# Issuing the loads of x from ScalarE's queue in phase 1, and moving the last down turn and the last load of wp

### What is the reference?

```python
xn = _layernorm(x)
q, k, v = heads(xn @ Wq.T), heads(xn @ Wk.T), heads(xn @ Wv.T)     # 16 heads of 64
q, k = elu(q) + 1.0, elu(k) + 1.0
kv_state = einsum('bhnd,bhne->bhde', k, v); k_state = k.sum(axis=2)
attn = einsum('bhnd,bhde->bhne', q, kv_state) / maximum(einsum('bhnd,bhd->bhn', q, k_state), 1e-6)
local = xp[:, :-2] * conv_w[:, 0] + xp[:, 1:-1] * conv_w[:, 1] + xp[:, 2:] * conv_w[:, 2] + conv_b
s = (attn + local) @ Wp.T + bp
# fp4_linear quantizes both operands to an FP4 grid in blocks of 16, scale = max|.| / 6
h = silu(fp4_linear(xn, w_gate)) * fp4_linear(xn, w_up)            # 1024 -> 2816
out = x + s * silu(fp4_linear(h, w_down))                          # 2816 -> 1024
```

### Which lines change?

In phase 1 the loads of x from the seventh on (28 of them) are issued by ScalarE, at units 6, 7, 15 and 16 of each group but the last, in place of SyncE behind the turns of `xnb`; the norm that frees the slot stands one unit earlier on ScalarE. In phase 2 the last down turn, `turn_wd(20)`, goes from the second tile, behind the turn of the first tile's last segment of h, to the first tile, right behind `turn_wd(18)`. The last of the four loads of `wp` goes from the first tile to the second tile on GpSimd, behind the product of that tile's second segment of h.

```diff
--- before.py
+++ after.py
@@ -514,7 +514,7 @@
             load_w(2)
             load_x(4)
             load_x(5)
-            nload = 6
+            nload = NT + 2
             nw = 3
             for n in range(LEAD):
                 slot(n)
@@ -526,9 +526,6 @@
                 if g_ + 1 < NG:
                     if l in (6, 7, 15, 16):
                         turn_xn(4 * (g_ + 1) + (6, 7, 15, 16).index(l))
-                        if nload < NT + 2:
-                            load_x(nload)
-                            nload += 1
                     if l == 20:
                         store_xn(g_ + 1)
                 for n in unit_slots.get(u, []):
@@ -589,8 +586,6 @@
             for j in range(NT + 1):
                 if j:
                     turn_h(j - 1, 2)
-                if j == 1:
-                    turn_wd(20)
                 if j < NT:
                     load_loc(j)
                     turn_h(j, 0)
@@ -620,6 +615,7 @@
                     y.sig(e.dma_start_transpose(out=xam[:], in_=att[:]), s_tat)
                     if j == 0:
                         turn_wd(18)
+                        turn_wd(20)
                     q = CLEAD + 2 * j + 1
                     if q < NC:
                         store_loc(q)
@@ -979,6 +975,12 @@
                         sums(i0 + (0, 2, 9, 11).index(l))
                     if l in (5, 6, 14, 15):
                         norm(i0 + (5, 6, 14, 15).index(l))
+                    if l in (6, 7, 15, 16):
+
+                        k = 6 + 4 * g_ + (6, 7, 15, 16).index(l)
+                        t = (k + 1) if k < NT - 1 else k - (NT - 1)
+                        a.wait_ge(s_xn, k - 2 + 1)
+                        a.sig(e.dma_start(out=X[:, k % 3, :], in_=x_t[t]), s_x[k % 3])
                 elif l % 3 == 1:
                     conv_products(a, l // 3)
 
@@ -1134,6 +1136,8 @@
                         job_out(g, nx, D)
                     n = job_h(j, 1)
                     job_product(g, n, yv(n)[:], D)
+                    if j == 1:
+                        load_cols(wp, wpT_d, 768, 256, s_wp)
                     if CLEAD + 2 * j < NC:
                         conv_sums(g, CLEAD + 2 * j)
                     if j == 0:
@@ -1153,8 +1157,7 @@
                     n = job_h(j, 2)
                     job_product(g, n, yv(n)[:, 0:SEGS[2][1]], SEGS[2][1])
                     if j == 0:
-                        for k in (2, 3):
-                            load_cols(wp, wpT_d, 256 * k, 256, s_wp)
+                        load_cols(wp, wpT_d, 512, 256, s_wp)
                     if CLEAD + 2 * j + 1 < NC:
                         conv_sums(g, CLEAD + 2 * j + 1)
```

### Where does the old version spend its time?

The page is one execution under the profiler, slowest core; times in us unless marked ns, Lnnn a source line. Parts: engine busy times, 40 slices in busy tenths (PEclk is TensorE's granted clock), DMA queues, the critical chain, the costliest instruction groups (busy, mean ns, idle before and its releaser), DMA issues.

```text
span 1644.4 us, 26466 instructions; the slowest of 8 cores (1636.1 to 1644.4 us)
## 1 busy us (share of the span) xinstructions
PE 1470.0 (89%) x7488; PEld 692.3 (42%) x7488; DVE 1158.3 (70%) x1852; ACT 734.7 (45%) x1210; POOL 1003.2 (61%) x675
## 2 busy tenths in 40 slices
PE   1588888887877769999999999999999999999997
PEld 0233333333333324544454445444544454444443
DVE  1487877787884456777777777677777777777764
ACT  3356556656565524434443444334434443343221
POOL 3456655666665456766676667666765676566443
PEclk9799998999999989999999999999999999999999
DMA  9986687797883794454445444554454445444431
GB/s 187 220 231 182 194 215 178 203 208 191 207 198 108 151 154 93 107 117 92 95 102 117 98 94 102 109 105 91 105 106 109 89 100 111 112 89 95 85 77 51
DMA packets 410609, 217.02 MB, mean 132 GB/s; under 512 B 341344, under 2 KB 387424, under 8 KB 410464
## 3 DMA queue, kind: packets, MB, share of 16 engines
q1 hardware_dynamic: 388736, 198.55, 53.0%
q0 software_dynamic: 12512, 8.39, 3.9%
q10 hardware_dynamic: 9216, 8.39, 1.7%
HBM read 110.15 MB, written 47.97 MB: 96 GB/s over the span
## 4 chain that ended last, share of the span: by engine, by line
PE 63%; DVE 9%; issue 8%; DMA 6%; POOL 5%; ACT 4%; SPq 2%; ACTq 0%; DVEq 0%; POOLq 0%
PE psGU L718 36%; PE psD L694 18%; PE psGU L746 7%; DVE Y L358 3%; POOL O L384 3%; DVE Y L360 2%; DVE bscale L340 2%; DMA W<-wd 2%; DMA X<-x 2%; ACT expo L961 1%; SPq L450 1%; ACT xqf L908 1%; PE psGU L772 1%; PE psGU L748 1%; ACT xnb L917 1%
## 5 line engine op out<-in xcount | busy, mean ns | idle before, releaser
L384 POOL TENSOR_TENSOR O<-Y,bscale 128x768 bf16<-128x768 f32 (+1 forms) x196 | 367.8, 1877 | 289.1 <-DVE Y L360 289.1
L376 ACT ACTIVATE psC<-Y 128x512 f32<-128x512 f32 (+1 forms) x392 | 219.0, 575 | 496.2 <-POOL Y L367 334.1
L367 POOL TENSOR_TENSOR Y<-Y,brs 128x1024 f32<-128x1024 f32 (+1 forms) x127 | 237.0, 1866 | 239.3 <-DVE brs L351 235.3
L718 PE MATMUL psGU<-wgT_q,xqf 128*128 128x512 bf16 (+1 forms) x1536 | 337.2, 363 | 10.0 <-ACT v_tm L955 7.3
L694 PE MATMUL psD<-wdT_q,hqfm 128*128 128x512 bf16 x1408 | 327.6, 381 | 9.9 <-DMA wdT_q<-wdq_d 8.8
L718 PE MATMUL psGU<-wuT_q,xqf 128*128 128x512 bf16 (+1 forms) x1536 | 335.7, 361 | 0.0
L360 DVE SCALAR_TENSOR_TENSOR Y<-psC,Y 128x512 f32<-128x512 f32 (+1 forms) x392 | 260.6, 665 | 41.6 <-DVE Y L358 0.9
L358 DVE SCALAR_TENSOR_TENSOR Y<-psC,Y 128x512 f32<-128x512 f32 (+1 forms) x392 | 257.6, 657 | 44.6 <-ACT psC L376 40.6
L718 PEld LDWEIGHTS psGU<-wgT_q,xqf 128*128 128x128 bf16 x1536 | 149.1, 98 | 164.6 <-issue 12.8
L718 PEld LDWEIGHTS psGU<-wuT_q,xqf 128*128 128x128 bf16 x1536 | 150.4, 98 | 154.4 <-issue 0.8
L694 PEld LDWEIGHTS psD<-wdT_q,hqfm 128*128 128x128 bf16 x1408 | 135.6, 98 | 164.2 <-issue 14.6
(11 more groups left out here) (70 smaller groups left out, 1317.7 us busy)
## 6 DMA issues: line engine op xcount, KB each, us to landing
X<-x SPq DMA_DIRECT2D x63, 512.0 KB, 4.8
out<-X SPq DMA_DIRECT2D x32, 512.0 KB, 2.7
W<-wg SPq DMA_DIRECT2D x22, 512.0 KB, 5.6
W<-wu SPq DMA_DIRECT2D x22, 512.0 KB, 5.4
xhc<-xnfm_d SPq DMA_DIRECT2D x64, 128.5 KB, 2.8
W<-wd SPq DMA_DIRECT2D x16, 512.0 KB, 6.4
xnfm_d<-xnfm SPq DMA_DIRECT2D x8, 1024.0 KB, 6.5
qfm_d<-qst ACTq DMA_DIRECT2D x64, 128.0 KB, 3.5
```

What stands on the lines that cost most here:

```text
L367: g.sig(g.e.tensor_tensor(yv(n)[:, 0:width].rearrange("p (b k) -> p b k", k=16), src.rearrange("p (b k) -> p b k", k=16), brs[:, n % 2, 0: ...
L376: a.sig(a.e.activation(c[:, 0:w], yv(n)[:, lo:lo + w], AF.Abs, scale=SHIFT), s_abs)
L384: g.sig(g.e.tensor_tensor(O[:, n % 3, 0:width].rearrange("p (b k) -> p b k", k=16), yv(n)[:, 0:width].rearrange("p (b k) -> p b k", k=16), ...
L718: ins = e.matmul(psGU[:, 2 * pr + k, 0:cw], xqfm[j % 2][:, kc, :], w[:, kc, c0:c0 + cw], start=(kc == 0), stop=(kc == KC - 1))
```

### How fast was the old version?

| | us |
|---|---|
| median of 3 runs | 1647.02 |
| lowest, highest | 1645.49, 1648.96 |
| profiled execution, its time | 1645.99 |
| its span (slowest core; cores 1636.1 to 1644.4) | 1644.4 |
| phase 1 | to about 552 |
| phase 2 | from about 552 |

### What happened to the run time?

About level: a run takes 0.23% less time than it did.

| | us |
|---|---|
| before, median of 20 runs | 1648.51 |
| after, median of 20 runs | 1644.88 |
| ratio after/before | 0.9977, 95% interval 0.997 to 0.9985 |
| predicted | 1651, slower |

The change makes the kernel 0.23% faster; a slower kernel was forecast. Four of the 20 runs before and six of those after were slower ones, with cores at a lower granted clock; the ratio and its interval compare the others, whose medians lie 3.5 us apart. The traces, of all eight cores, tell where the time went. The columns of this table are means over the cores: when phase 2 begins (its first gate product), how long after that the third part of the first down product (D) starts, how long after it the first projection (P) starts, and how long from P's start to the next gate product. The experiments stand in it too.

The account below looks back on a forecast made before the run. Phase 1 was taken as a loop of mixed waits between ScalarE, VectorE and GpSimd, phase 2 as bound by TensorE. The sum was -4 + 8 = +4 us, giving 1651 us, range 1641 to 1658.

Parts of the forecast that it names:

- 4 us less in phase 1: Phase 1: most of ScalarE's 9.6 us wait for x goes, 4 us issue price, a little less statistics wait; 4 us net.
- 8 more in phase 2: Phase 2, first projection: it starts near 626 to 627 us instead of 618.75, 7.5 to 8 us later.
- the x loads leave a queue in which they stood behind other engines' work, and the waits for x go: Phase 1, SyncE's queue: loads stood behind GpSimd's work; issued from ScalarE they come earlier, most of 9.6 us goes.
- a quarter of the issue time on ScalarE, 4 us, is paid on the path: Phase 1, ScalarE some 60% busy: 28 issues of 0.56 us, 16 us, a quarter of it, 4 us, on the path.
- the last load of wp, behind the gating product of the second tile, makes the projection wait: Phase 2: load issued near 619 us, landing in 6.9 to 13.7 us; projection starts 7.5 to 8 us later.
- 2 had been allowed: Phase 2, VectorE ahead of the gating product of tile 1: only about 2 us of slack (2.03 idle).
- moving the last down turn frees about 4 us, which the wait for wp then swallows: Phase 2, first down product: the turn of h goes sooner, about 4 us freed, but the projection's wait swallows it.
- The way to the other side that the prediction named: Both phases: late sums shorten phase 1's chain by some 12 us, wp lands in 7 us; the kernel ends at 1641.5.

### Why was the prediction wrong, point by point?

The main cause of the outcome: in phase 1 the wait of ScalarE for x, 8.6 us in the mean of the cores, is gone, and all of it shortens the kernel, while the late last load of wp takes back 7.5 us in phase 2. With the x loads moved alone the kernel took 0.9932 of the time before; with the two moves of phase 2 alone 1.0058; with both 0.9977. The forecast was 4 us less in phase 1 and 8 more in phase 2, 1651 us. Times "into phase 2" below are means of the cores, counted from the first gate product.

- **That the x loads leave a queue in which they stood behind other engines' work, and the waits for x go: right.** On core 3 SyncE issued one such load at 208.90 us, behind a turn and a store that waited for GpSimd; issued by ScalarE it went at 197.13 us, 9.86 us ahead of the sum that reads it and no longer 4.55, and the wait of 3.57 us between the sums vanished. No core waits for x any more.
- **That a quarter of the issue time on ScalarE, 4 us, is paid on the path: wrong, and this is the step that turned the sign.** The prediction took 28 issues at 0.56 us, SyncE's duration, and booked 4 us of them, so that 4 us of net gain were left. On ScalarE an issue took 0.34 us, 9.5 us in all, and phase 2 still began 8.5 us earlier with the x loads alone, out of 8.6 us of removed waits. The net gain was 8.5 to 9.3 us, not 4. ScalarE has time to spare for the issues (it was busy in 297 of the 492 us between 60 and 552 us); that each of them falls into such time is inferred from the sum. That a wait for x passes through whole was tested the other way round: with two of the four loads of a group issued a few units later, ScalarE waited 25.3 us for x in the mean, and phase 2 began 26.0 us later.
- **That the last load of wp, behind the gating product of the second tile, makes the projection wait: right, and the sum of 8 us is close to the 7.5 measured, in part by luck.** Two sizes in it were off and cancel. The projection started 5.0 us later, not 7.5 to 8: the gating product itself ran 62.7 us into phase 2, where before it ran 66.2 us into it (3.5 us earlier, where 2 had been allowed), and this load landed in 5.6 to 6.5 us. The product is earlier because GpSimd's stall ahead of it was gone: with the load put back it ran at 67.1. What was left out is the clock: after a wait of 7.1 us the projection's first half ran at 0.50 of the full clock, and the whole took 6.5 us in place of 4.0.
- **That moving the last down turn frees about 4 us, which the wait for wp then swallows: half right.** In the changed kernel the down part did start 2.8 us earlier. But with wp's last load put back it started 1.4 us later than in the kernel before (62.8 us into phase 2 against 61.4), and that kernel took 0.9935, no better than with the x loads alone. So the turn by itself brings nothing, and the earlier start needs the fourth load out of the first tile. GpSimd's stall before that load is not what comes last there: h was ready 54.6 us into phase 2, but its turn went only at 58.0, behind the two down turns, which took 8.9 us together beside the fourth load and 5.7 without it.
- **The way to the other side that the prediction named, some 12 us gained in phase 1 and a wp that lands in 7 us, is what came about in part.** In phase 1 8.5 to 9.3 us were measured, and its end at 1641.5 us was too low by 3.4.

The Trainium skill, "DMA: Bandwidth & Descriptors", section "Issuing engines are not separate DMA queues", states that DMAs started by ScalarE, SyncE or GpSimd run on the same 16 DMA engines, and that starting them on several only saves the sequencer's time of issue. The transfer itself agrees roughly: a load of x landed in 5.4 us (median) from SyncE and in 4.8 from ScalarE, each on the slowest core. The gain measured here comes from the place in the order: the first of the 28 loads went 12.4 us earlier from ScalarE (78.5 against 90.9 us), since it no longer stood behind entries that waited for other engines.

What stays open: how much of the fourth load's stall is the three loads ahead of it and how much the crowded DMA engines, and why the two down turns take longer beside that load. A place for it that neither stalls GpSimd nor comes late wasn't tried.

### What carries over to other kernels?

In this kernel the loads did best in the queue of the engine whose work frees their buffer, and that engine had time to spare: the wait removed came through whole (8.5 of 8.6 us), and 28 issues of 0.34 us cost nothing that could be seen. Try that place first where a load stands behind other engines' work. Before charging an added issue to the path, ask whether the engine has idle time around it, and before moving a load behind an engine's work, compare when that work is done with when the data is first read. When several moves come together, run each alone: here the x loads alone took 0.9932 of the time before and all the moves together 0.9977.

### What was not expected of the hardware?

- A wait of 7.1 us cost TensorE about 2.5 us more behind it: the first eight matmuls of the projection took 3.57 us in place of 1.89, at a granted clock of 0.50, on all eight cores. On the slowest core the work began again at 614.7 us; the granted clock was 0.50 until 620.0 and 1.00 from 620.5 on.
- The fourth load of wp issued behind three others held GpSimd's sequencer for 11.1 to 14.0 us (the eight cores of three kernels); issued 28 to 30 us after the third, it held it for nothing visible and landed in 5.4 to 6.5 us.
- Two transposing DMAs of the down weights held SyncE's queue for 8.9 us together (mean of the cores) where GpSimd issued the fourth load of wp beside them, and for 5.7 us where it didn't.
- The same DMA issue took 0.34 us (median) on ScalarE's queue and 0.56 to 0.66, by core, on SyncE's.
